# One edge-feature layer of a graph network: side tables loaded four chunks at a time, both one-hots made for two chunks at once

### Which function is being tuned?

```python
h = maximum(layernorm(x), 0.0)                             # (12500, 32), f32
e = concatenate([h[src], h[dst], edge_attr], axis=-1)      # (412500, 96)
v = relu(e @ W1 + b1) @ W2 + b2                            # W1 96x64, W2 64x32
x_cand = segment_max(v, dst, num_segments=N)
out = x + maximum(x_cand, h)
```

### What was edited?

- The side tables are loaded in groups of four chunks (`FOUR`), one half of the ring at a time: one DMA each for `loc`, `keep` and `end` of four chunks, and one (before: two) for the term rows of each chunk. One semaphore per half covers all seven.
- So that one DMA can fill a block-diagonal slot, `term_rows` in DRAM is twice as wide: 64 zeros, then 64 values. The zeros are written from SBUF with the values; VectorE clears them in the prologue. The clearing of `term_ring` (128x1024 f32) is gone.
- VectorE makes `edge_hot` for two chunks in one operation (128x1024) and `end_hot` for two in one (128x1024); both tiles have four slots. The number row in PSUM is 64 wide and broadcast, where it was copied eight times.
- GpSimd waits once for every two chunks: before filling the slots of chunks v and v+1 it waits until chunk v-7 has been turned, where it waited for chunk v-8 before chunk v and for v-7 before v+1. It counts `chunk_begun` once in two chunks.
- ScalarE loads and copies attributes for two chunks at a time. Several waits that other waits cover are gone on TensorE, ScalarE and VectorE.

```diff
-    term_dram = nc.dram_tensor("term_rows", (NP_ROWS, HID), F32, kind="Internal").ap()
-    loc_dram = nc.dram_tensor("loc_rows", (C, CE), BF16, kind="Internal").ap()
-    keep_dram = nc.dram_tensor("keep_rows", (C, CE), BF16, kind="Internal").ap()
+
+
+    term_dram = nc.dram_tensor("term_rows", (NP_ROWS + 1, 2 * HID), F32, kind="Internal").ap()
+    term_blocks = bass.AP(term_dram.tensor, 0, [[HID, 2], [2 * HID, NP_ROWS], [1, 2 * HID]])
+    loc_dram = nc.dram_tensor("loc_rows", (2, C, ANY), BF16, kind="Internal").ap()
+    keep_dram = nc.dram_tensor("keep_rows", (Q, C, 2 * P), BF16, kind="Internal").ap()
...
+        edge_hot = sb("edge_hot", [P, 4, 2, 2 * P])
+        end_hot = sb("end_hot", [P, 4, COLS, WIN], F32R)
...
+        term_rows = best[:, 0:2 * T * HID].rearrange("p (t k) -> p t k", k=2 * HID)
+        term_stage = term_rows[:, :, HID:2 * HID]
...
-            def load_aux(s, slot):
-                first = sp.value_load(firsts[0:1, bass.ds(s, 1)], min_val=0, max_val=N - 1)
-                sp.dma_start(loc_ring[:, slot, :],
-                             loc_dram[bass.ds(s, 1), :].rearrange("a (r e) -> (a r) e", r=2).unsqueeze(1)
-                             .broadcast_to([2, WIN, ANY])).then_inc(s_aux[slot], 16)
-                for b in range(2):
-                    sp.dma_start(term_ring[HID * b:HID * b + HID, slot, HID * b:HID * b + HID],
-                                 term_dram[bass.ds(first, WIN), :]).then_inc(s_aux[slot], 16)
-                sp.dma_start(keep_ring[:, slot, :],
-                             keep_dram[bass.ds(s, 1), :].rearrange("a (q c) -> (a q) c", q=Q).unsqueeze(1)
-                             .broadcast_to([Q, D, 2 * P])).then_inc(s_aux[slot], 16)
-                sp.dma_start(end_ring[:, slot, :], end_dram[bass.ds(s, 1), :].rearrange("a (p k) -> (a p) k", p=P)
-                             ).then_inc(s_aux[slot], 16)
+            def load_aux(s, half, count):
+                lo = FOUR * half
+                hi = lo + count
+                sp.dma_start(loc_ring[:, lo:hi, :].rearrange("p c e -> p (c e)"),
+                             loc_dram[:, bass.ds(s, count), :].rearrange("r c e -> r (c e)").unsqueeze(1)
+                             .broadcast_to([2, WIN, count * ANY])).then_inc(s_aux[half], 16)
+                for slot in range(FOUR):
+                    first = sp.value_load(firsts[0:1, bass.ds(s + min(slot, count - 1), 1)], min_val=0, max_val=N - 1)
+                    sp.dma_start(term_ring[:, lo + slot, :], term_blocks[:, bass.ds(first, WIN), :]
+                                 ).then_inc(s_aux[half], 16)
+                sp.dma_start(keep_ring[:, lo:hi, :].rearrange("p c n -> p (c n)"),
+                             keep_dram[:, bass.ds(s, count), :].rearrange("q c n -> q (c n)").unsqueeze(1)
+                             .broadcast_to([Q, D, count * 2 * P])).then_inc(s_aux[half], 16)
+                sp.dma_start(end_ring[:, lo:hi, :],
+                             end_dram[bass.ds(s, count), :].rearrange("c (p k) -> p c k", p=P)
+                             ).then_inc(s_aux[half], 16)
...
-            sp.dma_start(term_dram[T * P:NP_ROWS, :], zeros[:]).then_inc(S["term_stored"], 16)
+            sp.dma_start(term_dram[T * P:NP_ROWS + 1, :], zeros[:]).then_inc(S["term_stored"], 16)
+            sp.wait_ge(S["zeros_ready"], 2)
             for a, z in h_parts:
                 groups = -(-z // Q)
                 sp.wait_ge(s_term_out[0], (groups + 1) // 2)
                 sp.wait_ge(s_term_out[1], groups // 2)
                 sp.dma_start(term_dram[a * P:z * P, :].rearrange("(t p) k -> p t k", p=P),
-                             term_stage[:, a:z, :]).then_inc(S["term_stored"], 16)
+                             term_rows[:, a:z, :]).then_inc(S["term_stored"], 16)
...
-            for s in range(RING):
-                load_aux(s, s)
-
-            def step(s, slot):
-                sp.wait_ge(S["pick_ready"], s - (RING - 1))
-                load_aux(s, slot)
-
-            def next_idx(i, n):
-
-                sp.wait_ge(s_gather[RING - 1], i * (2 * TURN) + (n - 1) * TURN)
-                load_idx(i * (2 * RING * COLS) + n * (RING * COLS), n % 2)
-
-            for s in range(RING, RING + PRE):
-                step(s, s % RING)
-            next_idx(0, 2)
-            with sp.Fori(0, PAIRS) as i:
-                for u in range(2 * RING):
-                    v = RING + PRE + u
-                    step(i * (2 * RING) + v, v % RING)
-                    if u % RING == RING - 1:
-                        next_idx(i, 3 + u // RING)
-            for s in range(RING + PRE + 2 * RING * PAIRS, C):
-                step(s, s % RING)
-
-            sp.wait_ge(S["best_done"], C)
+            load_aux(0, 0, FOUR)
+            load_aux(FOUR, 1, FOUR)
+            def turn(i, n):
+                sp.wait_ge(S["pick_ready"], i * RING + (RING * n - FOUR))
+                load_aux(i * RING + RING * n, 0, FOUR)
+                sp.wait_ge(s_gather[RING - 1], i * TURN + n * TURN)
+                load_idx(i * (RING * COLS) + (n + 1) * (RING * COLS), (n + 1) % 2)
+                sp.wait_ge(S["pick_ready"], i * RING + RING * n)
+                load_aux(i * RING + (RING * n + FOUR), 1, FOUR)
+            turn(0, 1)
+            with sp.Fori(0, (C // RING - 2) // 2) as k:
+                for n in range(2):
+                    turn(k * 2, 2 + n)
+            sp.wait_ge(S["pick_ready"], C - C % RING - FOUR)
+            load_aux(C - C % RING, 0, C % RING)
...
-                if not known(i) or v >= RING:
-                    pool.wait_ge(S["feat_turned"], i * (2 * RING) + (v - RING + 1))
-                pool.sem_inc(S["chunk_begun"], 1)
+                if (not known(i) or v >= RING) and v % 2 == 0:
+                    pool.wait_ge(S["feat_turned"], i * (2 * RING) + (v - RING + 2))
+                if v % 2 == 0:
+                    pool.sem_inc(S["chunk_begun"], 1)
...
-                pe.wait_ge(S["attr_set"], i * RING + v + 1)
-                if later(i, v):
-                    pe.wait_ge(S["feat_t_ready"], i * RING + v)
+                if not later(i, v):
+                    pe.wait_ge(S["attr_set"], 1)
...
-                pe.wait_ge(S["edge_hot_ready"], i * RING + v + 1)
-                pe.wait_ge(s_aux[slot], (i + v // RING) * AUX + AUX)
-                pe.matmul(ps_hid[:], term_ring[:, slot, :], edge_hot[:, two, :, :].rearrange("p b c -> p (b c)"),
+                if v % 2 == 0:
+                    pe.wait_ge(S["edge_hot_ready"], i * (RING // 2) + v // 2 + 1)
+                pe.matmul(ps_hid[:], term_ring[:, slot, :], edge_hot[:, v % 4, :, :].rearrange("p b c -> p (b c)"),
...
-                if not known(i) or v + RING < C:
-                    set_attr(i, v + RING)
-                if at is not None:
-                    act.wait_ge(S["attr_set"], i * RING + v + RING + 1)
-                    load_attr(at, v % AHEAD)
+                m = (v - 1 + RING) // 2
+                if v % 2 and (not known(i) or 2 * m < C):
+                    set_attr(i, m, 1 if known(i) and 2 * m == C - 1 else 2)
+                    if at is not None:
+                        act.wait_ge(S["attr_set"], i * (RING // 2) + m + 1)
+                        load_attr(at, m, 1 if known(i) and at == LAST else 2)
...
-            nc.vector.memset(term_ring[:], 0.0).then_inc(S["blocks_ready"], 1)
...
+                    dve.wait_ge(S["h_stored"], EVEN)
+                    nc.vector.memset(term_rows[:, 0:T // 2, 0:HID], 0.0).then_inc(S["zeros_ready"], 1)
...
-            for k in range(COLS):
-                nc.vector.tensor_copy(iota_view[:, k, :], iota_i[:])
-            nc.vector.engine_nop().then_inc(S["const_ready"], 1)
+            nc.vector.tensor_copy(place_col[0:WIN, :], place_i[0:WIN, :])
+            nc.vector.tensor_scalar(place_col[WIN:P, :], place_i[WIN:P, :], float(WIN), None, ALU.subtract)
+            nc.vector.tensor_copy(ps_iota[:, 0:WIN], iota_i[:]).then_inc(S["const_ready"], 1)
...
-            def place_edges(i, v):
-                dve.wait_ge(s_aux[v % RING], (i + v // RING) * AUX + AUX)
-                if later(i, v - 1):
-                    dve.wait_ge(S["hid_sum"], i * RING + v - 1)
-                nc.vector.tensor_scalar(edge_hot[:, v % 2, :, :].rearrange("p b c -> p (b c)"),
-                                        loc_ring[:, v % RING, :], place[:, 0:1], None,
-                                        ALU.is_equal).then_inc(S["edge_hot_ready"], 1)
-
-            def place_ends(i, v):
-                if later(i, v - 1):
-                    dve.wait_ge(S["pick_ready"], i * RING + v - 1)
-                nc.vector.tensor_tensor(end_hot[:, v % 2, :, :], iota_view,
-                                        end_ring[:, v % RING, :].unsqueeze(2).broadcast_to([P, COLS, WIN]),
-                                        ALU.is_equal).then_inc(S["end_hot_ready"], 1)
+            def place(i, v, count):
+                if v % FOUR == 0:
```

(87 more changed lines are left out.)

18 lines of the change are left out of this document (4 added, 14 removed).

### What did one profiled run look like?

How to read it: one execution, slowest core, us unless ns; L and a number is a source line. 1 busy time by engine, 2 the same in 40 slices (tenths; PEclk the granted TensorE clock), 3 DMA queues, 4 the chain that set the end, 5 groups by cost and what they waited for, 6 DMA issues and landing times.

```text
span 4117.6 us, 41726 instructions
## 1 busy us (share of the span) xinstructions
PE 2396.8 (58%) x7428; PEld 1256.0 (31%) x7428; DVE 1293.7 (31%) x3352; ACT 952.5 (23%) x2054; POOL 3076.8 (75%) x3253
## 2 busy tenths in 40 slices
PE   2665655555655665556656555655555565556555
PEld 1333323333332332333323333333333233323233
DVE  6422322322332223223222322322232232323324
ACT  3322222222222222222222222222222222222221
POOL 6777777777777777777777777777777777777775
PEclk9867777777777677777676777777777777777777
DMA  6422232222222222222222222222222222222221
GB/s 163 79 51 50 47 53 49 50 49 52 50 47 53 49 50 47 53 49 48 52 50 49 48 53 49 48 51 51 49 48 52 51 48 51 50 50 46 53 44 26
DMA packets 492276, 216.50 MB, mean 53 GB/s; under 512 B 228951, under 2 KB 490138, under 8 KB 492261
## 3 DMA queue, kind: packets, MB, share of 16 engines
q0 software_dynamic: 103680, 53.11, 13.7%
q1 hardware_dynamic: 278965, 110.39, 10.0%
q10 hardware_dynamic: 109616, 52.85, 4.5%
HBM read 207.12 MB, written 8.90 MB: 52 GB/s over the span
## 4 chain that ended last, share of the span: by engine, by line
POOL 68%; issue 23%; DMA 4%; DVE 2%; PE 2%; SPq 1%; POOLq 0%; ACT 0%; DVEq 0%
POOL feat L401 68%; DMA feat<-h_rows,idx 4%; PE ps_feat L459 1%; DVE keep_stage L764 0%; SPq L232 0%; POOLq L398 0%; DVE feat L901 0%; PE ps_spare L470 0%; POOLq L399 0%; DVE best L855 0%; DVE edge_hot L760 0%; DVE end_stage L772 0%; DVE best L249 0%; DVE best L711 0%; DVE best L721 0%
## 5 line engine op out<-in xcount | busy, mean ns | idle before, releaser
L401 POOL DMA_INDIRECT feat<-h_rows,idx x3224 | 3060.2, 949 | 1002.0 <-issue 967.1
L459 PE MATMUL ps_feat<-ident,feat 128*128 128x128 f32 x1612 | 389.6, 389 | 1616.3 <-DMA feat<-h_rows,idx 1616.3
L841 DVE TENSOR_TENSOR best<-ps_picked,best 32x64 f32 x1612 | 356.2, 221 | 2440.3 <-PE ps_picked L516 2422.0
L459 PEld LDWEIGHTS ps_feat<-ident,feat 128*128 128x128 f32 x1612 | 254.7, 195 | 1699.4 <-issue 1689.2
L481 PE MATMUL ps_hid<-feat_t,w_blk 128*128 128x512 f32 x806 | 675.2, 936 | 15.1 <-ACT feat_t L638 15.1
L638 ACT COPY feat_t<-ps_feat 128x512 f32<-128x512 f32 x403 | 235.9, 585 | 1724.1 <-PE ps_feat L459 1723.1
L628 ACT ACTIVATE hidden<-ps_hid,b_col 128x512 f32<-128x512 f32 x403 | 276.9, 687 | 1077.7 <-PE ps_hid L484 1074.6
L484 PE MATMUL ps_hid<-edge_hot,term_ring 128*128 128x512 f32 x806 | 506.2, 715 | 7.4 <-DVE edge_hot L814 7.4
L516 PE MATMUL ps_picked<-end_hot,ends 128*128 128x256 f32 x1612 | 474.2, 443 | 1.1 <-DVE ends L828 0.9
L516 PEld LDWEIGHTS ps_picked<-end_hot,ends 128*128 128x128 f32 x1612 | 358.7, 309 | 283.5 <-issue 278.6
L493 PE MATMUL ps_val<-hidden,w_blk 128*64 128x256 f32 x1612 | 424.1, 623 | 0.7 <-ACT hidden L628 0.6
(11 more groups left out here) (93 smaller groups left out, 360.4 us busy)
## 6 DMA issues: line engine op xcount, KB each, us to landing
attr_ring<-edge_attr_in ACTq DMA_DIRECT2D x403, 128.0 KB
feat<-h_rows,idx POOLq DMA_INDIRECT x3224
loc_ring<-loc_rows SPq DMA_DIRECT2D x403, 128.0 KB
keep_ring<-keep_rows SPq DMA_DIRECT2D x403, 64.0 KB
term_ring<-term_rows SPq DMA_DIRECT2D x806, 16.0 KB
end_ring<-end_rows SPq DMA_DIRECT2D x403, 2.0 KB
term_rows<-best SPq DMA_DIRECT2D x3, 896.0 KB
idx<-src_cols_in SPq DMA_DIRECT2D x51, 32.0 KB, 1.7
```

Of the source, the lines that this page charges most:

```text
L401: nc.gpsimd.indirect_dma_start(feat[:, slot, k, 0:D], None, h_dram, bass.IndirectOffsetOnAxis(ap=idx[:, v % (2 * RING), k:k + 1].bitcast(U ...
L459: mm = pe.transpose(ps_feat[:, to:to + P], feat[:, slot, 2 * c:2 * c + 2, :].rearrange("p a k -> p (a k)"), ident[:])
L841: mm = nc.vector.tensor_tensor(col, ps_pick[D * q:D * q + D, WIN * q:WIN * q + WIN], col, ALU.max)
```

### How long did it take before?

| | value |
|---|---|
| time, median of 3 runs | 4120.82 us (4120.35 to 4120.98) |
| profiled execution, its own time | 4119.48 us |
| span of its trace | 4117.6 us |
| GpSimd (POOL) busy | 3076.8 us, 75% |
| TensorE (PE) busy | 2396.8 us, 58% |
| VectorE (DVE) busy | 1293.7 us, 31% |
| ScalarE (ACT) busy | 952.5 us, 23% |
| DMA, mean over the span | 53 GB/s; 165 GB/s in the first 100 us |
| chain that ended last | POOL 68%, issue 23%, DMA 4%, DVE 2%, PE 2% |

### What was predicted before the run?

GpSimd's back-to-back gathers were taken to bound the loop, so only the start could move the end much: 4120.8 - 0.9 (clearing) + 11 (stall) + 1 (longer one-hot) = 4132 us, range 4121 to 4143.

### Faster or slower?

Run time went up by 1.4%.

The changed kernel took 4177.58 us (median, 4173.30 to 4180.88), the kernel before, run beside it, 4120.90 us: a ratio of 1.0138, 95% interval 1.0125 to 1.0151. That is 57 us slower, where 11 us slower was forecast.

A forecast was written before the change was run, and what follows sets the result against it.

The forecast's parts named there:

- That GpSimd bounds the loop, and that what the other engines save is off its path: Loop: 3,224 back-to-back gathers on GpSimd set the time; savings on VectorE, TensorE, ScalarE and the sync queue lie off this path.
- I add 1 us: Loop: a few gathers are stretched beside the one-hot; for the operation twice as long, 1 us was added.
- The stall at the start: Chunk 8's gathers: GpSimd, ready at 110.8 us, waits about 11 us for chunk 1, turned near 121.6 us.
- The late writing of the doubled term rows: Start, backed-up queue: 3.1 MB more of term_rows to write, 11 to 17 us in full, taken as 9 us.
- 4 us later: Start: the first tables land with those of three other chunks, about 1 MB together, 4 us later.
- The gain ahead of the first gather: Prologue: VectorE leads to the first gather; clearing 1,024 fewer elements saves 0.9 us.
- The strongest way named for the other side: Start: wider rows cost DMA nearly nothing, tables land by 109 us, GpSimd stands 2 us or less; 4121 us.

### Why was the prediction wrong?

**The outcome's main cause.** 39 of the 58 us between the spans are lost in the loop, where GpSimd issues gathers back to back and VectorE's operation that makes the one-hot `edge_hot` holds them up. Made for two chunks at a time it takes 0.73 us, for one 0.46 us. With the one-hot made by a comparison of two tensors (tensor_tensor, 1.2 us) whose column lies in PSUM, the changed kernel fell from 4177.58 to 4124.00 us and the loop's loss from 52.5 us to nothing; the same comparison with both operands in SBUF took 4235.05 us. With the operation made per chunk again it fell to 4147.59 us; the kernel before with nothing but the paired operation rose from 4120.98 to 4139.11 us.

**That GpSimd bounds the loop, and that what the other engines save is off its path: right.** VectorE's busy time fell by 42.8 us, ScalarE's by 19.1 us, and the instructions from 41,726 to 33,695, for no gain in time.

**The term that failed: "I add 1 us" for the longer one-hot in the loop.** It measured 38.9 us. The prediction spoke of a few stretched gathers and gave no working for the 1 us. In the trace before there were 124, up to 0.26 us each, and they cost 13.6 us together. Nor does the cost go by the operation's length alone: it goes by when in a gather the operation begins. From two places in the changed kernel's timeline: a gather starting at 2021.63 us, with a one-hot from 2021.47 to 2022.20 us, is 0.44 us late, as if it had stood from 0.13 us after its start to the operation's end; one starting at 2044.54 us, with a one-hot from 2044.98 to 2045.71 us, is 0.35 us late, as if it had stood from 0.82 us after its start. The two marks are 0.69 us apart, and 0.56 us from the second to the next gather's first.

The 789 paired one-hots, after 170 us, of four kernels bear it out (the changed one, the kernel before with only this operation paired, and the changed one with GpSimd's waits per chunk or with the first tables in two sets). Of those begun 0.13 to 0.46 us into a gather, all 152 delayed it. Of those begun between 0.75 us into a gather and 0.08 us ahead of the next, 287 of 293 delayed the next. All 196 begun from 0.07 us ahead of a gather to 0.09 us into it cost nothing: the gather was ahead of them at the first mark, and they ended before the second. So the longer operation is free only in a stretch of about 0.16 us of the 1.249 us between gathers; for one of 0.46 us the same marks leave about 0.87 us. Before, 124 of 390 operations cost a gather anything; after, 170 of 198.

The moments are not spread evenly. In the changed kernel every second one-hot came at nearly the same point, 1.09 us after a gather's start in the median; only 14 of these 99 were free, and they cost 35.9 us. With GpSimd waiting for each chunk by itself the median was 1.15 us, 55 of the 99 were free, and they cost 14.8 us; the other half of the one-hots cost 18.0 us in both kernels. Three kernels with the same operation, and other timing at the start or other table loads, lost 31.6, 31.7 and 37.3 us in the loop. So the paired operation costs 18 to 39 us over the 13.6 us of before, and much of the difference goes with a shift of 0.06 us. Why the changed kernel has the worse point was not settled.

The Trainium skill, SBUF — State Buffer, section "Who interferes with whom", states that VectorE and GpSimd share one pair of SBUF ports, held by an operation of VectorE in a two-port mode for its whole length, and that an operation with two SBUF inputs contends with a GpSimd instruction that reads SBUF; with at most one SBUF input, outside those modes, it does not contend with GpSimd. The runs agree: 52.5 us lost with the tensor_scalar form, 108.4 us with two inputs in SBUF, none with one in PSUM. No profile names the mode of an operation; its speed hints at it in the changed kernel's trace: a tensor_scalar over 1,020 elements that took 0.90 us, from 37.35 us on, held a gather up (1.20 us at 37.86 us), and one over as many that took 4.68 us, from 45.80 us on, held none.

**The stall at the start: right in kind, undersized.** The prediction had the ninth chunk's gathers wait for chunk 1 (the second) to be turned and gave it 11 us; it was 17.4 us. (The gather at 111.66 us that it took for the ninth chunk's first is the eighth's last; the ninth's began at 112.91 us, which makes its own figure about 9.6 us.) The late writing of the doubled term rows was sized well: the first table load was issued 7.1 us later (105.60 instead of 98.46 us), where I took 9. The step that failed here is the landing of the first set of four chunks' tables, "4 us later": before, one chunk's tables were used 6.2 us after their first issue (98.46 to 104.61 us); the set of four took 22.3 us (105.60 to 127.94 us), 16 us more. I had divided 1 MB by the queue's best rate over large transfers. The loads of the trace before would have said otherwise: chunk by chunk they were issued every 4.1 to 4.3 us (98.46, 102.58, 106.88 us) for 226 KB, 54 GB/s, at which the set's 1,032 KB take about 19 us, an estimate. Of the 22.3 us the sync queue spent 12.54 us issuing the four term loads, where before the first chunk's two took 1.19 us; what held it there no run shows. Only the first chunk's part is needed first, and one semaphore for all four makes it wait for the last. With the first set split in two the stall fell to 9.7 us; with GpSimd waiting for each chunk by itself, to 8.8 us.

**The gain ahead of the first gather: right.** 0.9 us was expected from the clearing that went away, and 1.3 us came. The stall took it back, as the prediction had allowed for: the ninth chunk's gathers start when chunk 1 is turned, however early GpSimd is ready.

**Not foreseen: a gather of 4.49 us.** It took 3.55 us longer than usual and cost nothing in the end, since without it GpSimd would have stood that much longer at the ninth chunk. It began 0.06 us after the new memset (2.67 us) and went on when the next operation, which reads two stretches of `dst_rows` from SBUF, had ended. The memset alone is not shown to hold a gather: beside the 5.29 us memset of the kernel before, from 111.15 us on, all gathers took 0.94 us. What held this one during the first 2.5 us stays open.

**The strongest way named for the other side**, tables landing by 109 us and no stall, did not occur: they landed at about 127.9 us.

### What carries over to other kernels?

Where GpSimd issues DMAs back to back and bounds the kernel, price each VectorE operation that runs beside it by its form, its operands and its length, not by its share of VectorE: two short operations may fit between the moments at which a gather can be held, where the merged one does not, and moving one operand to PSUM can make even a slower operation free. When loads are grouped, ask what the first consumer waits for: a group is as late as its last part, and at the start of a loop nothing hides it. Price such a group by the pitch of the same small loads in the trace, not by the best rate of large ones.

### What did the runs show of the hardware?

- A gather (indirect DMA issued by GpSimd, 0.94 us) can be held at about 0.13 and at about 0.82 us after its start, to the end of the VectorE operation. A tensor_scalar holds it at the first mark only if begun more than 0.07 us ahead of it, at the second only if begun less than 0.48 us into it. The mean extra was 0.45 us for a tensor_scalar of 0.73 us begun 1.05 to 1.15 us after the start of the gather before, and 0.19 us for one of 0.46 us begun there.
- The tensor_tensor operation with both inputs in SBUF (1.20 us) held gathers at the first of these marks only: begun 0.15 to 1.0 us into a gather, it left that gather alone and delayed the next (0.53 us on average when begun at 0.7). This would fit a gather that first reads its indices from SBUF and later writes its descriptors, but the runs do not show what it does at either mark.
- The hold works both ways: a tensor_scalar of 0.73 us begun 0.49 to 0.72 us into a gather ended 1.46 us after that gather's start in all 92 cases, so it took up to 0.97 us, and the gather was on time.
- Memsets of 5.29 us and a tensor_scalar of 4.68 us over 1,020 elements held no gather up.
- Operations of 1.2 us with one operand in PSUM (`end_hot`, and `edge_hot` in the kernel that took 4124.00 us) held no gather up.
